# An attention block whose norms of q and k come out as tokens by heads, with a transpose per group

## The edit

A norm job is now four small products with `squares` as the stationary operand, so its 512 tokens come out on the partitions, 16 numbers each, in place of one product of 512 columns. VectorE's reduction of it reads 16 numbers per partition. The maximum over the 128 partitions is then taken by a new job, `turn`: TensorE transposes `norm2` (128x8) and VectorE reduces the result and makes `by_head` from it. The job stands one step ahead of `bound`, after `sums`; before, `by_head` was made behind the last norm's reduction, ahead of the drain of `sums`. The bound job is one product in place of two. Because a job is added, later jobs swap banks.

```diff
@@ job lists (the same insertion ahead of every in-loop bound) @@
-    (10, ("norm", "k", 1, 1, 0)), (10, ("sums", 1)), (12, ("bound", 1, 0)),
+    (10, ("norm", "k", 1, 1, 0)), (10, ("sums", 1)), (11, ("turn", 1, 0)), (12, ("bound", 1, 0)),
...
-    (26, ("norm", "k", 1, 0, 1)), (26, ("sums", 3)), (28, ("bound", 0, 1)),
+    (26, ("norm", "k", 1, 0, 1)), (26, ("sums", 3)), (27, ("turn", 0, 1)), (28, ("bound", 0, 1)),
...
@@ prologue @@
-    (("norm", "q", 1, 0, 1), 2), (("bound", 0, 1), 3), (("v", 0, 1), 4), (("v", 1, 1), 5),
+    (("norm", "q", 1, 0, 1), 2), (("turn", 0, 1), 3), (("bound", 0, 1), 2), (("v", 0, 1), 4), (("v", 1, 1), 5),
...
@@ tiles @@
-        head_sb = sb("head_sb", [P, P + HQ])
-        same_head, head_mask = sb("same_head", [P, P], BF16), head_sb[:, P:P + HQ]
+        head_sb = sb("head_sb", [P, 2 * HQ])
+        same_head, head_mask = sb("same_head", [P, HQ], BF16), head_sb[0:2 * HQ, HQ:2 * HQ]
...
-        norms = sb("norms", [P, 2, NH])
-        norm2 = sb("norm2", [P, 2])
-        by_head = sb("by_head", [P, 2, HQ])
+        norms, norm2 = sb("norms", [P, 2, NH, HQ]), sb("norm2", [P, 2, HQ])
+        norm_max, by_head = sb("norm_max", [2 * HQ, 1]), sb("by_head", [2 * HQ, HQ])
@@ VectorE @@
-            def largest_norms(G):
-                nc.vector.tensor_reduce(norm2[:, :], norms[:, :, :], AX_X, ALU.max).then_inc(bound_link, 1)
-                dve.wait_ge(bound_link, 4 * G + 1)
-                nc.vector.tensor_tensor(by_head[:, :, :], head_mask.unsqueeze(1).broadcast_to([P, 2, HQ]),
-                                        norm2[:, :].unsqueeze(2).broadcast_to([P, 2, HQ]), ALU.mult)\
+            def larger_half(G):
+                nc.vector.tensor_tensor(norm2[:, :, :], norms[:, :, 0, :], norms[:, :, 1, :], ALU.max)\
+                    .then_inc(bound_link, 1)
+
+            def largest_norms(bank, number):
+                nc.vector.tensor_reduce(norm_max[:, :], bank[0:2 * HQ, 0:P], AX_X, ALU.max).then_inc(job_drained, 1)
+                dve.wait_ge(job_drained, number)
+                nc.vector.tensor_scalar(by_head[:, :], head_mask, norm_max[:, 0:1], None, ALU.mult)\
                     .then_inc(bound_link, 1)
...
                 elif job[0] == "norm":
                     _, kind, h, g, nxt = job
-                    nc.vector.tensor_reduce(norms[:, int(kind == "k"), h:h + 1], bank[:, :], AX_X,
+                    nc.vector.tensor_reduce(norms[:, int(kind == "k"), h, :],
+                                            bank[:, 0:HALF // P * HQ].rearrange("p (c j) -> p j c", j=HQ), AX_X,
                                             ALU.max).then_inc(job_drained, 1)
                     G = group_number(bd, g, nxt)
                     if part_number(G, kind, h) == 2 * NH * (G + 1):
                         dve.wait_ge(job_drained, drained)
-                        largest_norms(G)
+                        larger_half(G)
+                elif job[0] == "turn":
+                    largest_norms(bank, drained)
@@ TensorE @@
-                    ins = nc.tensor.matmul(bank[:, :], same_head[:, :], squares[:, (n - 1) % 2, :], start=True, stop=True)
+                    for c in range(HALF // P):
+                        ins = nc.tensor.matmul(bank[:, HQ * c:HQ * c + HQ], squares[:, (n - 1) % 2, P * c:P * c + P],
+                                               same_head[:, :], start=True, stop=True)
+                elif job[0] == "turn":
+                    _, g, nxt = job
+                    pe.wait_ge(gps_constants, 3)
+                    pe.wait_ge(bound_link, 4 * group_number(bd, g, nxt) + 1)
+                    ins = nc.tensor.transpose(bank[0:2 * HQ, 0:P], norm2[:, :, :].rearrange("p q j -> p (q j)"), ident[:, :])
                 elif job[0] == "bound":
                     _, g, nxt = job
                     pe.wait_ge(bound_link, 4 * group_number(bd, g, nxt) + 2)
-                    for e in range(2):
-                        ins = nc.tensor.matmul(bank[:, 0:HQ], ones[:, 0:1].broadcast_to([P, P]), by_head[:, e, :],
-                                               start=e == 0, stop=e == 1)
+                    ins = nc.tensor.matmul(bank[:, 0:HQ], ones[0:2 * HQ, 0:1].broadcast_to([2 * HQ, P]), by_head[:, :],
+                                           start=True, stop=True)
@@ host @@
-    same = (head[:, None] == head[None, :]).astype(np.float32)
-    share = (head[:, None] == np.arange(HQ)[None, :]).astype(np.float32) * np.float32((1 + 2.0 ** -6) / (2 * D))
+    same = (head[:, None] == np.arange(HQ)[None, :]).astype(np.float32)
+    share = same * np.float32((1 + 2.0 ** -6) / 2)
```

More of the change, by code:

```diff
@@ L77 @@
     ("mean",), ("var",), ("norm", "q", 0, 0, 1), ("q", 0, 0, 1), ("norm", "k", 0, 0, 1), ("k", 0, 0, 1), ("bias",),
-    ("norm", "k", 1, 0, 1), ("norm", "q", 1, 0, 1), ("bound", 0, 1), ("v", 0, 1), ("k", 1, 0, 1), ("q", 1, 0, 1),
-    ("v", 1, 1),
+    ("norm", "k", 1, 0, 1), ("norm", "q", 1, 0, 1), ("turn", 0, 1), ("bound", 0, 1), ("v", 0, 1), ("k", 1, 0, 1),
+    ("q", 1, 0, 1),    ("v", 1, 1),
 ]
@@ L85 @@
     (4, ("norm", "q", 0, 1, 0)), (6, ("k", 0, 1, 0)), (6, ("norm", "q", 1, 1, 0)), (8, ("k", 1, 1, 0)),
-    (8, ("norm", "k", 0, 1, 0)), (10, ("norm", "k", 1, 1, 0)), (10, ("sums", 1)), (12, ("bound", 1, 0)),
+    (8, ("norm", "k", 0, 1, 0)), (10, ("norm", "k", 1, 1, 0)), (10, ("sums", 1)), (11, ("turn", 1, 0)), (12, ("bound", 1, 0)),
     (12, ("v", 0, 1)), (14, ("v", 1, 1)), (16, ("q", 0, 0, 1)), (18, ("sums", 2)), (20, ("q", 1, 0, 1)),
     (20, ("norm", "q", 0, 0, 1)), (22, ("k", 0, 0, 1)), (22, ("norm", "q", 1, 0, 1)), (24, ("k", 1, 0, 1)),
-    (24, ("norm", "k", 0, 0, 1)), (26, ("norm", "k", 1, 0, 1)), (26, ("sums", 3)), (28, ("bound", 0, 1)),
+    (24, ("norm", "k", 0, 0, 1)), (26, ("norm", "k", 1, 0, 1)), (26, ("sums", 3)), (27, ("turn", 0, 1)), (28, ("bound", 0, 1)),
     (28, ("v", 2, 1)), (30, ("v", 3, 1)),
@@ L94 @@
     (6, ("norm", "q", 1, 1, 0)), (8, ("k", 1, 1, 0)), (8, ("norm", "k", 0, 1, 0)), (10, ("norm", "k", 1, 1, 0)),
-    (10, ("sums", 1)), (12, ("bound", 1, 0)), (12, ("out", 0, 0, 1)), (14, ("out", 1, 0, 1)), (18, ("sums", 2)),
+    (10, ("sums", 1)), (11, ("turn", 1, 0)), (12, ("bound", 1, 0)), (12, ("out", 0, 0, 1)), (14, ("out", 1, 0, 1)), (18, ("sums", 2)),
     (20, ("out", 0, 1, 1)), (22, ("out", 1, 1, 1)), (26, ("sums", 3)), (28, ("out", 0, 0, 0)), (30, ("out", 1, 0, 0)),
@@ L705, in _ @@
             dve.wait_ge(heads_loaded, 16)
-            nc.vector.tensor_copy(same_head[:, :], head_sb[:, 0:P]).then_inc(constants, 1)
+            nc.vector.tensor_copy(same_head[:, :], head_sb[:, 0:HQ]).then_inc(constants, 1)
             for job in PROLOGUE_DRAINS[2:]:
@@ L900, in _ @@
             for p, job in enumerate(PROLOGUE):
-                if job == ("bound", 0, 1):
+                if job == ("turn", 0, 1):
                     fill(Before, v_first, PROLOGUE.index(v_first), halves=(0,), signal=False)
```

## The computation

```python
xn = _group_norm(x, gn_scale, gn_bias).reshape(B, Cc, N)      # B 16, Cc 256, N 1024, 8 heads of d 32
q = jnp.einsum('oc,bcn->bon', wq, xn) + bq[None, :, None]
k = jnp.einsum('oc,bcn->bon', wk, xn) + bk[None, :, None]
v = jnp.einsum('oc,bcn->bon', wv, xn) + bv[None, :, None]
...
attn = jnp.einsum('bhcn,bhcm->bhnm', q, k) * (1.0 / jnp.sqrt(jnp.float32(d)))
attn = jax.nn.softmax(attn, axis=-1)
out = jnp.einsum('bhnm,bhcm->bhcn', attn, v).reshape(B, Cc, N)
out = jnp.einsum('oc,bcn->bon', wo, out) + bo[None, :, None]
return x + out.reshape(B, Cc, H, W)
```

## Where the time went without the edit

| | before |
|---|---|
| time, median of 3 runs | 234.4 us (234.28 to 234.73) |
| profiled execution, its own time | 233.52 us |
| its span on the slowest core | 231.7 us |
| TensorE busy | 212.8 us, 92% |
| VectorE busy | 178.6 us, 77% |
| ScalarE busy | 161.5 us, 70% |
| norm reductions on VectorE, 128x512 (12 in the loop, 4 in the prologue) | 0.68 to 0.69 us each |

### Its profile

The page is one execution under the profiler, slowest core; times in us unless marked ns, Lnnn a source line. Parts: engine busy times, 40 slices in busy tenths (PEclk is TensorE's granted clock), DMA queues, the critical chain, the costliest instruction groups (busy, mean ns, idle before and its releaser), DMA issues.

```text
span 231.7 us, 3404 instructions; the slowest of 8 cores (228.5 to 231.7 us)
## 1 busy us (share of the span) xinstructions
PE 212.8 (92%) x1264; PEld 114.4 (49%) x1264; DVE 178.6 (77%) x219; ACT 161.5 (70%) x174; POOL 57.2 (25%) x31
## 2 busy tenths in 40 slices
PE   7678799699995999999999999999998998999992
PEld 7557785355361553555365535553543453345361
DVE  3587867868999964997899559969993699189962
ACT  2275299489977387899777979996777777777400
POOL 8508843100800016002500250034005300610000
PEclk9999999799999799999999999999999999999998
DMA  6936433303300012133200202440003001200203
GB/s 147 308 101 259 146 142 137 138 0 140 137 0 0 3 62 77 65 150 115 83 0 3 100 36 76 154 176 10 0 3 91 0 3 41 50 1 3 80 11 91
DMA packets 10260, 18.17 MB, mean 78 GB/s; under 512 B 1152, under 2 KB 2304, under 8 KB 10240
## 3 DMA queue, kind: packets, MB, share of 16 engines
q1 hardware_dynamic: 10240, 17.90, 22.7%
HBM read 3.22 MB, written 2.10 MB: 23 GB/s over the span
## 4 chain that ended last, share of the span: by engine, by line
PE 69%; DVE 16%; ACT 5%; issue 5%; DMA 2%; POOL 0%; SPq 0%; ACTq 0%; DVEq 0%; POOLq 0%
PE st L872 24%; PE po L887 21%; PE pj L812 7%; PE pj L752 6%; DVE acc_v L679 6%; PE pj L783 5%; ACT probs L475 4%; DMA xs<-x 2%; DVE xl L553 2%; DVE scaled L542 2%; PE st L895 1%; DVE norms L651 1%; PE pj L838 1%; PE po L752 1%; DVE part_l L636 1%
## 5 line engine op out<-in xcount | busy, mean ns | idle before, releaser
L475 ACT ACTIVATE probs<-st,neg_bound 128x1024 f32<-128x1024 f32 x128 | 137.0, 1115 | 43.2 <-PE st L872 38.8
L872 PE MATMUL st<-qs,ks 128*128 128x512 f32 x256 | 80.7, 433 | 3.0 <-ACT probs L475 2.6
L679 DVE TENSOR_TENSOR acc_v<-acc_v,probs 128x2048 f32<-128x2048 f32 x32 | 73.2, 2287 | 2.2 <-ACT probs L475 0.6
L385 POOL TENSOR_TENSOR acc_g<-probs 128x1024 f32<-128x1024 f32 x16 | 38.2, 2411 | 129.0 <-ACT probs L475 129.0
L872 PEld LDWEIGHTS st<-qs,ks 128*128 128x128 f32 x256 | 43.6, 192 | 46.9 <-ACT probs L475 27.1
L887 PE MATMUL po<-probs,v 128*32 128x512 f32 x512 | 62.7, 607 | 0.0
L887 PEld LDWEIGHTS po<-probs,v 128*32 128x32 f32 x512 | 13.6, 110 | 32.6 <-issue 30.8
L599 DVE STREAM_TRANSPOSE scratch<-pj 128x512 f32<-128x512 f32 x7 | 5.0, 711 | 20.0 <-PE pj L783 20.0
L679 DVE TENSOR_TENSOR acc_v<-acc_g,probs 128x2048 f32<-128x2048 f32 x8 | 18.3, 2284 | 0.0
L636 DVE SCALAR_TENSOR_TENSOR part_l<-pj,vec,part_h 128x512 fp32r<-128x512 f32 x13 | 9.7, 748 | 6.1 <-ACT part_h L404 6.1
L895 PE MATMUL st<-group_mean 128*128 128x128 f32 x80 | 11.6, 308 | 1.7 <-DVE group_mean L492 1.7
(11 more groups left out here) (139 smaller groups left out, 205.4 us busy)
## 6 DMA issues: line engine op xcount, KB each, us to landing
qs<-part_h SPq DMA_DIRECT2D x16, 256.0 KB, 2.5
ks<-part_h SPq DMA_DIRECT2D x12, 256.0 KB, 2.6
qs<-part_l SPq DMA_DIRECT2D x8, 256.0 KB, 2.5
ks<-part_l SPq DMA_DIRECT2D x6, 256.0 KB, 2.6
out<-xs SPq DMA_DIRECT2D x3, 512.0 KB, 4.0
xs<-x SPq DMA_DIRECT2D x4, 256.0 KB, 4.4
xs<-x SPq DMA_DIRECT2D x1, 1024.0 KB, 9.0
ks<-oh SPq DMA_DIRECT2D x4, 256.0 KB, 2.6
```

The costliest lines, as they stand in the source:

```text
L385: nc.gpsimd.tensor_tensor(acc_g[:, hs, :], probs[:, (T - 1) % RING, hs, :], probs[:, T % RING, hs, :], ALU.add).then_inc(added_g, 1)
L475: nc.scalar.activation(probs[:, T % RING, 2 * h:2 * h + 2, :], st[h][:, :, :], ACT.Exp, bias=neg_bound[:, g:g + 1], scale=SCALE).then_inc( ...
L679: nc.vector.tensor_tensor(acc_v[:, :, :], before[:, :, :], probs[:, T % RING, :, :], ALU.add).then_inc(added_v, 1)
L872: ins = nc.tensor.matmul(st[e][:, j, :], ks[0:K, g, 2 * e + j, P * m:P * m + P], qs[0:K, g, 2 * e + j, HALF * h:HALF * h + HALF], start=Tr ...
```

## On the chip

New time over old: 1.0825, so slower.

The changed kernel took 253.2 us (median of 4, 252.1 to 254.3), the kernel before beside it 234.3 us: a ratio of 1.0825, 95% interval 1.0787 to 1.0863, or 18.8 us more. The forecast was 240.9 us, at most 243.5.

What follows compares the result with a forecast made beforehand. The prediction took TensorE to bound the kernel from about 76 us on. Waits of 2.6, 2.6 and 1.8 us at the bounds, less 0.5 in the prologue, made 6.5 us over 234.4: 240.9 us, range 237.5 to 243.5.

Steps and rivals of the forecast that it cites:

- TensorE bounds the loop, and what VectorE saves there is worth nothing: From about 76 us TensorE is the bound; shorter norm reductions save about 6 us of VectorE in the loop, all behind TensorE.
- The second and third bound cost a wait of 2.6 us each: At both bounds TensorE waits some 2.6 us for `by_head`, which hangs on VectorE's drain of `turn` behind the step 11 add.
- The first bound: TensorE waits some 6 us instead of 2.44, VectorE gains about 1.6 from shorter reductions: net 1.5 to 2, summed as 1.8.
- The sum: Whole kernel: 2.6 + 2.6 + 1.8 - 0.5 = 6.5 us over 234.4, so 240.9 us.
- The prologue gains 0.5 us: Before the loop: extra exchange costs about 0.5 us, shorter reductions save 1.1 on the chain, a gain of some 0.5.
- TensorE's own work is even: In the norm jobs, one product of 512 columns costs TensorE the same as four short ones with their weight loads.
- The other side: VectorE's step 11 add ends before TensorE reaches the bound; stalls vanish, the stretch before 76 us is relieved: 233.0 us; faster 0.05.

## Afterwards

### Why the prediction was right in direction and far too low

The forecast was 240.9 us (237.5 to 243.5), the measured time 253.2. The main cause of the loss is where the bound jobs stand: `by_head` hangs on VectorE's drain of the new transposition, which comes behind an add of 2.28 us, and TensorE stands still until then, at each of the three bounds in the loop, and runs on at half clock behind it. With all of the change kept and the bound jobs alone one step later, the kernel took 237.0 us (median of 10, 233.2 to 260.5); with GpSimd also held back until the first `by_head` is made, 233.6 us, a ratio of 1.0002 (0.9974 to 1.0029).

- *TensorE bounds the loop, and what VectorE saves there is worth nothing.* Right. VectorE's busy time fell from 178.6 us to 172.9 in the kernel with the bounds one step later, which is as fast as the kernel before.
- *The second and third bound cost a wait of 2.6 us each.* The mechanism and the size were right: 2.85 and 2.82 us on the slowest core. The first bound was put at a net 1.8; the wait went from 2.44 to 5.19 us, a net 2.75. The shorter reductions had been counted there with 1.6 us; VectorE began its add 8.4 us behind the start of TensorE's sums (74.73 against 66.37) instead of 9.5 (70.47 against 61.02), a gain of 1.1.
- *The sum.* This is the step that failed: it counted a wait as the time that TensorE stands still and no more. Behind the wait the granted clock was 0.50, and products of 0.40 us took 0.63. Between the second and third bound, a core that fell to half clock took 51.13 us and one that did not, after the same wait, 48.48: 2.65 us more, which doubles the price of the wait. All eight cores fell behind the first bound, four of eight behind the second, and the slowest one each time. The price could be read before: behind the wait of 2.44 us at the first bound four of the eight cores of the kernel before fell to half clock and took 1.6 us longer to the second bound. With the waits left in place but filled with products that nobody reads, and GpSimd held back in the prologue, the kernel took 240.7 us with clocks of 0.979 to 1.000. That this is the forecast's 240.9 is in part luck: the first bound had been put too low by 1.0 us and the prologue's gain did not come, while 1.6 us of TensorE's own work were saved that had been put at nothing.
- *The prologue gains 0.5 us.* Wrong in sign. On seven cores the first scores began 8.2 to 9.0 us behind the start of GpSimd's fill of `ks`, before 8.3 to 9.4 on all eight (five of them at 8.36 to 8.38): no gain shows. On the eighth, `by_head` began 0.01 us behind a GpSimd subtraction instead of 0.13 us ahead of it and took 4.71 us instead of 0.22; the first scores came 6.4 us later than before. The start had been as close before, 0.02 to 0.03 us ahead on all eight cores, but there `by_head` was a product of two tensors, and now it is one with a number per partition. It was costed as one number for all cores, where the metric takes the unluckiest. In the kernel with the bounds one step later, holding GpSimd back moved the median from 237.0 to 233.6 us; an execution of the changed kernel in which no core had the long product took 249.1 us against 253.2.
- *TensorE's own work is even.* Nearly: a norm job and the start of the next work lie 0.18 to 0.19 us apart instead of 0.32, in 12 jobs some 1.6 us, which is part of the tenths that come back between the bounds.
- *The other side:* VectorE would run so far ahead that its add is over when TensorE comes. It did not. At the second and third bound VectorE began the drain of the sums, ahead of that add, 2.4 us behind the start of TensorE's sums, before 2.3. The sums take 1.9 us of this, and the drain began only when a tiny instruction ahead of it was done, which lasted until GpSimd's own sum ended: 2.20 us for the new maximum of `norm2`, 1.33 for `by_head` before. There the time saved in the reductions never reached the add.

Together, for the 18.8 us: some 7 us for the three waits with the clock kept (240.7 against 234.0 us, ratio 1.0296), and the other 12 for the half clock behind the waits and for the prologue on the slowest core. These two are not cleanly divided: the 249.1 us of a single execution without the long product puts the prologue at about 4 of them, as its 3.4 us in the other kernel do, and leaves about 8 for the clock.

What stays open is why, in some executions of the kernels with these waits, both cores of a pair ran from the first bound on at a granted clock of about 0.81. The changed kernel did it in 2 of 5 executions on one chip (262.3 and 268.2 us) and in none of the first 4; with GpSimd held back it did in 9 of 10. With TensorE kept busy in the waits it did in none of 4. Kernels without the new waits do it too, but seldom: the kernel before in 1 of 37 executions (258.6 us, all four cores of one die at 0.81 to 0.83), the one with the bounds one step later in 1 of 20 (260.5 us). That the waits bring it more often is likely from this, but was not isolated.

### What to carry to other kernels

When a job of several engines gets one more handover, find the place of each end in the queue of the engine that serves it: what stands ahead of it there, not how long it takes, made up most of its latency here. Price a wait of a TensorE that was fully busy at up to twice its length: here 2.85 us of wait cost 2.65 us more where the clock fell, 2.44 us cost 1.6 more, and nothing where it stayed. Look in the trace of the kernel before for a wait of like length, and move the job by the one step that suffices; two steps brought the wait back elsewhere. With a metric that takes the slowest of eight cores, look at every core: a race that one core in eight loses is paid in full.

### What the runs showed of the hardware

- Behind a wait of 2.8 us the clock was 0.50 on four cores and stayed at 1.00 on the other four, in the same execution and at the same instruction; behind one of 5.2 us it was 0.50 on all eight, and behind one of 2.44 us, in the kernel before, it fell on four of eight. The Trainium skill ("TensorE: Matmul & The Clock Gate", "What's actually happening") says that 1.2 GHz is the default and that activity releases the 2.4 GHz; the run with the waits filled agrees, with clocks of 0.979 to 1.000.
- A VectorE product of 32 numbers can take 4.71 us: it did not get in between two GpSimd instructions that followed each other. In the loop the tiny maximum of `norm2` (128x8, two tensors in SBUF) took 2.20 us at 120.14 on core 3, until GpSimd's sum ended, where it took 0.17 us without one, at 69.88.
- Which instructions meet matters, on both engines. In the kernel with the bounds one step later and GpSimd held back, core 6, with the subtraction from 24.42 to 25.70 and a fill from 25.64 on:

```profile
25.01 0.70 DVE L572 TENSOR_TENSOR running<-running,largest 128x1 f32<-128x1 f32 x1
25.75 0.14 DVE L574 TENSOR_SCALAR loose<-running 1x1 int32<-1x1 f32 x1
25.98 0.16 DVE L578 SCALAR_TENSOR_TENSOR neg_bound<-largest,neg_scale 128x1 f32<-128x1 f32 x1
```

  The maximum of two tensors waits for the subtraction, to 25.71, and the instructions behind it run beside the fill, though `by_head`, 4 numbers on each of 8 partitions, waited through such a fill. Whether the old form of `by_head` would have lost less in the prologue was not run.
- A granted clock of 0.81, neither of the two levels of 0.50 and 1.00, held for tens of microseconds on pairs of cores (on one core of a run with GpSimd held back, from 84 to 126 us, with TensorE fully busy), with 16 products of `values` in 2.31 us instead of 1.92.
